# First norm and projection of an adaLN block taken by halves of the tokens, with other places for the sums and splits ahead of them

## The chip, the cores and the metric

The kernel runs on the 8 cores of one Trainium2 chip, one program on all of them, without traffic between cores. The metric is the device time of the slowest core, in microseconds. Core 2b and core 2b+1 work on batch b: each holds all 1024 tokens of its batch and gives out half of them.

## The reference, cut to what matters

```python
mod = (silu(c) @ wmod).reshape(B, 6, 1, E)          # c: 4 x 1024, wmod: 1024 x 6144
sa, ca, ga, sb, cb, gb = mod[:, 0..5]               # ga and gb are kept away from zero
h = layernorm(x) * (1 + ca) + sa                    # x: 4 x 1024 x 1024
x = x + ga * attention(h)                           # 16 heads, causal; q, k, v = h @ W.T
h = layernorm(x) * (1 + cb) + sb
x = x + gb * ffn(h)                                 # linear layer with top-2 of 8 LoRA experts
```

All in float32. The change is in the first line of `h` and in the first pair of heads that is projected from it, with the two vectors `sa` and `ca` of the modulation.

## The kernel before, in words

Everything is written by hand for each engine: five instruction streams (SyncE issues the loads, GpSimd, TensorE, ScalarE, VectorE), ordered by semaphores. Each stream runs in its own written order; an instruction that waits holds up all behind it on its engine.

**Precision.** A matrix product in float32 is made of three products of a fast format: operand = hi + lo, result = hi·hi + hi·lo + lo·hi. So each operand is split: ScalarE copies it to a rounded hi, another engine subtracts (`_lo` tiles). `W_hi`, `W_lo` hold the q, k, v weights of one pair of heads, `hT_hi`, `hT_lo` the transposed, normed tokens (8 feature tiles k of 128 by 1024 tokens).

**First stage (0 to about 91 us), the one that is changed.**

1. SyncE loads 8 token tiles `xn` (128 tokens by 1024), the q and k weights of pair 0, then eight slices `early_w` of 1 MB, one for each feature tile k, into a ring of four; the v weights come behind the second slice, after q's low part is done.
2. VectorE takes `bn_stats` of all 8 token tiles (L875), then one chain of small dependent instructions for all tiles (`norm_statistics`, L148 to L165, and L881). ScalarE normalises 5 tiles (L733), VectorE 3 (L886).
3. VectorE makes the modulation sums for one feature tile after the other (loop at L897): for tile k, eight products of a 128x256 piece with one value of silu(c) for each partition, on two accumulators, and one addition (L906, L909, L916). TensorE sums the partitions with two groups of tiny matmuls against a column of ones (`early_columns`, L525), VectorE copies the columns of tile k to `mod_cols` (L891, L892).
4. For each k: TensorE transposes 8 blocks of `xn` into `psT` (L540), ScalarE applies scale and shift (L742, two halves), copies to `hT_hi` (L746), GpSimd subtracts for `hT_lo` (L410). Then TensorE does the first projection for four units (L557): unit 0 is q of this core's own tokens, units 1 and 2 are k of the own and of the other tokens, unit 3 is v of the own tokens. A unit is 512 tokens, 24 matmuls of 128x512 (8 k by 3 products). hi·hi and hi·lo run first, then lo·hi, which waits for GpSimd.
5. Splits of the first weights: ScalarE W_hi of q and k (L727), GpSimd W_hi of v (L397) and all W_lo (L402). TensorE runs 13 and 4 matmuls of no use (`warm_up`, L566) ahead of the loop.

**Behind it.** `qk_hi`/`qk_lo` (L703, L826, L829) write the q and k of pair 0; SyncE swaps the halves of q by DMA (`swap_q`, L328); the last unit (v of the other tokens, L504) is projected in the meantime. Then eight rounds n = 0 to 7 of attention with 11 slots each: scores (L451), row maximum, exp, transposes, context, and in the gaps the projection of the next pair by a fixed `PLAN`. GpSimd splits the weights of the coming pairs (L397, L402). In round 7, slot 0 covers 18 of the matmuls of the last unit, though `parts_of` gives it 16 of them (`FIRST_V`); slot 1 then starts at 16.

## Time and profile before

| | |
|---|---|
| median of 3 runs | 593.61 us (592.62 to 593.73) |
| the profiled execution's own time | 594.62 us |
| its span (slowest core, core 7) | 592.8 us; the other cores 583.3 to 590.5 us |
| busy over the span | TensorE 518.1 us (87%), VectorE 420.6 (71%), ScalarE 243.2 (41%), GpSimd 169.6 (29%) |
| first matmul of the last unit of pair 0 (L504) on the 8 cores | 82.4 to 85.5 us |
| first scores (L451) on the 8 cores | 88.5 to 91.5 us |
| HBM read, written | 54.57 MB, 2.10 MB |

The span runs from the first to the last instruction of a core. A busy share is a mean over stages that have different limits; what the first stage costs is read from its own stretch. The granted clock is the TensorE clock that the chip gave, as a share of full speed; it has two levels, 1.2 and 2.4 GHz.

### The profile page before, as it was taken

What the parts mean: (1) busy time and instruction counts of PE and PEld (TensorE: products, weight loads), DVE (VectorE), ACT (ScalarE), POOL (GpSimd) and SP (SyncE); (2) the same over time, 40 slices, a digit from 0 to 9 for tenths busy, and PEclk for the clock granted to TensorE, in tenths of its full rate; (3) what the DMA queues carried; (4) which work ended last, traced back from release to release, by engine and by line L of the source; (5) the groups of instructions that cost most, each with busy time, mean ns of one, the idle gap of its engine ahead of it and who ended that gap; (6) DMA issues with size and microseconds to landing.
All of it is one profiled execution on the core that took longest, in us unless ns stands there. A gap on an engine that the chain in (4) does not pass through costs nothing. (4 is left out here: it accounts for less than half of the span.)

```text
span 592.8 us, 7436 instructions; the slowest of 8 cores (583.3 to 592.8 us)
## 1 busy us (share of the span) xinstructions
PE 518.1 (87%) x2723; PEld 431.6 (73%) x2723; DVE 420.6 (71%) x762; ACT 243.2 (41%) x460; POOL 169.6 (29%) x84
## 2 busy tenths in 40 slices
PE   0357796999999999999999999999966978799995
PEld 0246684887788787788788788888745855599995
DVE  4899835866874886785776776585377259978864
ACT  1244353453553453463444445354276144132220
POOL 1343446202502312322222222110059254300220
PEclk9967997999999999999999999999987897899998
DMA  7965206152152242240242142212099050110001
GB/s 241 317 186 206 78 12 202 72 142 72 72 142 72 72 142 70 74 142 36 63 106 105 52 109 102 63 27 90 1 244 339 40 191 41 35 35 2 37 36 71
DMA packets 15141, 61.35 MB, mean 103 GB/s; under 512 B 2176, under 2 KB 2560, under 8 KB 13056
## 3 DMA queue, kind: packets, MB, share of 16 engines
q1 hardware_dynamic: 15104, 60.87, 32.8%
q8 instruction: 22, 0.36, 0.2%
q14 instruction: 15, 0.12, 0.1%
HBM read 54.57 MB, written 2.10 MB: 96 GB/s over the span
## 5 line engine op out<-in xcount | busy, mean ns | idle before, releaser
L504 PE MATMUL psX<-hT_hi,W_hi 128*128 128x512 f32 x280 | 114.6, 409 | 0.7 <-ACT Zs L692 0.7
L504 PE MATMUL psX<-hT_lo,W_hi 128*128 128x512 f32 x281 | 110.6, 394 | 0.0
L504 PE MATMUL psX<-hT_hi,W_lo 128*128 128x512 f32 x281 | 110.5, 393 | 0.0
L397 POOL TENSOR_TENSOR W_hi<-W_in,ones 128x1024 fp32r<-128x1024 f32 x22 | 42.2, 1919 | 218.4 <-PE psX L504 205.3
L669 ACT ACTIVATE PT_hi<-psT 128x512 fp32r<-128x512 f32 (+1 forms) x96 | 47.0, 525 | 67.2 <-PE psT L469 66.8
L469 PE MATMUL psT<-identf,Pb 128*128 128x128 f32 x320 | 50.3, 284 | 15.7 <-DVE Pb L800 9.0
L402 POOL TENSOR_TENSOR W_lo<-W_in,W_hi 128x1024 fp32r<-128x1024 f32 x24 | 57.4, 2395 | 22.7 <-ACT W_hi L727 21.0
L808 DVE TENSOR_TENSOR PT_lo<-psT,PT_hi 128x512 fp32r<-128x512 f32 (+1 forms) x96 | 54.2, 591 | 11.1 <-ACT PT_hi L669 11.1
L504 PEld LDWEIGHTS psX<-hT_hi,W_lo 128*128 128x128 f32 x281 | 52.9, 188 | 11.2
L504 PEld LDWEIGHTS psX<-hT_hi,W_hi 128*128 128x128 f32 x280 | 53.1, 190 | 9.9 <-ACT Zs L692 1.1
L504 PEld LDWEIGHTS psX<-hT_lo,W_hi 128*128 128x128 f32 x281 | 53.2, 189 | 8.9
L790 DVE TENSOR_REDUCE negmax<-psB 128x1 f32<-128x512 f32 (+1 forms) x32 | 30.6, 955 | 36.9 <-PE psB L454 36.6
L469 PEld LDWEIGHTS psT<-identf,Pb 128*128 128x128 f32 x320 | 36.4, 144 | 26.0 <-DVE Pb L800 18.2
L800 DVE TENSOR_SCALAR Pb<-Pb,rinv 128x256 f32<-128x256 f32 (+1 forms) x64 | 54.7, 854 | 0.3
L488 PE MATMUL psPV<-PT_hi,Vs 128*128 128x256 f32 x192 | 48.9, 290 | 2.2 <-DVE Vs L835 2.2
L489 PE MATMUL psPV<-PT_lo,Vs 128*128 128x256 f32 x192 | 46.6, 289 | 0.0
L692 ACT ACTIVATE Zs<-psX 128x512 f32<-128x512 f32 x35 | 20.9, 598 | 62.5 <-PE psX L504 62.5
L488 PEld LDWEIGHTS psPV<-PT_hi,Vs 128*128 128x128 f32 x192 | 38.1, 198 | 5.2 <-issue 3.7
L851 DVE SCALAR_TENSOR_TENSOR mod_acc<-late_w,c_silu,mod_acc 128x1024 f32<-128x1024 f32 x28 | 38.3, 1368 | 1.5 <-DMA late_w<-in_wlate 1.4
L657 ACT ACTIVATE Pb<-psA,negmax 128x256 f32<-128x256 f32 (+1 forms) x32 | 22.1, 690 | 41.3 <-DVE negmax L790 41.3
L790 DVE TENSOR_REDUCE negmax<-psA 128x1 f32<-128x256 f32 (+1 forms) x32 | 21.7, 679 | 24.3 <-PE psA L454 24.2
L489 PEld LDWEIGHTS psPV<-PT_lo,Vs 128*128 128x128 f32 x192 | 38.3, 200 | 0.0
(256 smaller groups left out, 1067.6 us busy)
## 6 DMA issues: line engine op xcount, KB each, us to landing
late_w<-in_wlate SPq DMA_DIRECT2D x32, 512.0 KB, 5.4
W_in<-in_wqkv SPq DMA_DIRECT2D x24, 512.0 KB, 5.5
early_w<-in_wearly SPq DMA_DIRECT2D x8, 1024.0 KB, 7.6
Ww_in<-in_w SPq DMA_DIRECT2D x4, 1160.0 KB, 16.6
xn<-in_x SPq DMA_DIRECT2D x8, 512.0 KB, 10.2
Qx<-Qs SPq DMA_DIRECT2D x16, 256.0 KB, 3.7
Wo_in<-in_wo SPq DMA_DIRECT2D x4, 1024.0 KB, 14.7
xt<-in_x SPq DMA_DIRECT2D x4, 512.0 KB, 11.4
```

The lines of the kernel that those rows point to most:

```text
L397: pool.tensor_tensor(out=W[0][:, part, :, :], in0=W_in[:, n % 2, :, :], in1=ones[:, 0:1].rearrange("p (a b) -> p a b", a=1).broadcast_to([ ...
L402: pool.tensor_tensor(out=W[1][:, part, :, :], in0=W_in[:, n % 2, :, :], in1=W[0][:, part, :, :].bitcast(F32), op=ALU.subtract).then_inc(w_ ...
L469: last = pe.transpose(psT[i % 2][:, t * P:(t + 1) * P], Pb[:, u % 2, (k0 + t) * P:(k0 + t + 1) * P], identf[:, :])
L488: pe.matmul(psPV[:, q], v, hi[:, k, q], start=k == 0, stop=False)
L489: last = pe.matmul(psPV[:, q], v, lo[:, k, q], start=False, stop=k == tiles - 1)
L504: last = pe.matmul(out, weight, moving, start=i == 0, stop=i == ZMM - 1)
L657: act.activation(Pb[:, u % 2, 0:width], psS[u % 2][:, 0:width], ACT.Exp, bias=negmax[:, u:u + 1], accum_out=rowsum[:, u:u + 1]).then_inc(e ...
L669: act.activation(hi[:, k0:k0 + nk, q:q + P], psT[i % 2][:, 0:nk * P].rearrange("p (k q) -> p k q", q=P), ACT.Copy).then_inc(pthi_done, 1)
L790: dve.tensor_reduce(negmax[:, u:u + 1], psS[u % 2][:, 0:key_tiles(u) * P], AX.X, ALU.max, negate=True).then_inc(max_done, 1)
L800: dve.tensor_scalar(Pb[:, u % 2, 0:width], Pb[:, u % 2, 0:width], rinv[:, u:u + 1], None, ALU.mult).then_inc(norm_done, 1)
L808: dve.tensor_tensor(lo[:, k0:k0 + nk, q:q + P], psT[i % 2][:, 0:nk * P].rearrange("p (k q) -> p k q", q=P), hi[:, k0:k0 + nk, q:q + P].bit ...
L851: ins = dve.scalar_tensor_tensor(out=acc[:, :], in0=late_w[:, i % 2, :], scalar=c_silu[:, k:k + 1], in1=acc[:, :], op0=ALU.mult, op1=ALU.add)
```

## The change

- **Order of loads.** Own four token tiles, q weights, then sixteen slices of 512 KB (`early_piece`) in a ring of 8, with k weights behind the second, v weights behind the fourth (into a buffer of their own, `first_v_in`, which is half of `late_w`), the other four token tiles behind the eighth.
- **Norm by halves.** `norm_rows` does `bn_stats`, the chain of statistics and the normalisation for four tiles, own tiles first; ScalarE and VectorE normalise two tiles each. The chain of small instructions is run twice.
- **Modulation sums in three groups of feature tiles** (0 to 3, 4 and 5, 6 and 7) on one accumulator each: 8 instructions of 128x1024, then twice 8 of 128x512. The columns go through TensorE in three groups of 8, 4 and 4 matmuls, and ScalarE copies them, not VectorE.
- **Splits of the first weights.** ScalarE makes all three W_hi, VectorE all three W_lo. GpSimd does no split of pair 0.
- **Sixteen steps instead of eight.** `FIRST_STEPS` is a list of (half, k): own k 0 to 3, other k 0 to 3, own 4, 5, other 4, 5, own 6, 7, other 6, 7. A step transposes 4 blocks, scales and copies 128x512, and projects three units (own half: q, k, v) or one (other half: k). Transposes of step i+2 stand between the hi and lo products of step i. Four buffers `affine` (in `Pb`) instead of two.
- **Other.** One warm-up of 8 matmuls behind the fifth modulation sum. In round 7, slot 0 covers `min(hi, 18)` matmuls, which is 16, so that two matmuls that were run twice are run once.

The host lays the slices out in the new order. The diff, cut to what is new; the old lines are those printed above:

```diff
+EARLY_RING = 8
+NORM_ACT = 2
+WARM_UP = 8
+OWN_HALF, OTHER_HALF = range(2)
+HALF_UNITS = ((0, 1, 3), (2,))
+HIS_FIRST, LO_SECOND = (0, 2), (1,)
+MOD_GROUPS = ((0, 1, 2, 3), (4, 5), (6, 7))
+GROUP_PIECES = (range(0, 8), range(8, 12), range(12, 16))
+FIRST_STEPS = tuple((half, k) for tiles in MOD_GROUPS for half in (OWN_HALF, OTHER_HALF) for k in tiles)
+COLUMNS_BEHIND = {6: 1, 10: 2}
+FIRST_Z = {unit: i + 1 for i, unit in enumerate((*HALF_UNITS[0], *HALF_UNITS[1], 4))}
...
+def z_count(pair, unit):
+    return val(pair, ZUNITS, unit + 1) if pair else FIRST_Z[unit]
...
+        early_w = [nc.alloc_sbuf_tensor_at(f"early_w{i}", [P, E], F32, offset=arena_at + 4 * TT * E + i * 4 * E)
+                   for i in range(EARLY_RING)]
...
+        early_acc = (acc[:, :], late_w[:, 0, 0:HALF], late_w[:, 0, HALF:E])
+        first_v_in = late_w[:, 1, :].rearrange("p (k q) -> p k q", q=P)
+        affine = Pb.rearrange("p a (b q) -> p (a b) q", q=HALF)
...
+        def w_loads(n):
+            return n // 2 + 1 - (n % 2 == 0 and n > 2)
...
+                if pair:
+                    sp.wait_ge(w_ready, max(n - 1, 3))
...
+            def load_early(i):
+                if i >= EARLY_RING:
+                    sp.wait_ge(early_sum, i - EARLY_RING + 1)
+                sp.dma_start(early_w[i % EARLY_RING][:, :], wearly[i, :, :]).then_inc(early_loaded[i % EARLY_RING], 16)
...
+            def load_x(half):
+                for t in range(half * OWN, (half + 1) * OWN):
+                    sp.dma_start(xn[:, t, :], x[t * P:(t + 1) * P, :]).then_inc(x_loaded[t], 16)
+            load_x(OWN_HALF)
             load_w(0, 0)
...
+            for i in GROUP_PIECES[0]:
+                load_early(i)
+                if i == 1:
+                    load_w(0, 1)
+                if i == 3:
+                    sp.dma_start(first_v_in, wqkv[0, 2, :, :, :]).then_inc(first_v_loaded, 16)
+            load_x(OTHER_HALF)
+            for group in (1, 2):
+                for i in GROUP_PIECES[group]:
+                    load_early(i)
...
+            for i in range(len(FIRST_STEPS) - 1):
+                pool.wait_ge(lnhi_done, i + 1)
+                pool.tensor_tensor(out=h_half(1, i), in0=affine[:, i % 4, :], in1=h_half(0, i).bitcast(F32),
...
+            def early_columns(group):
+                pe.wait_ge(early_sum, KT * (group + 1))
+                if group:
+                    pe.wait_ge(mod_ready, 2 * group)
+                for i in range(2 * len(MOD_GROUPS[group])):
+                    last = pe.matmul(psPV[:, i:i + 1], early_acc[group][:, i * P:(i + 1) * P], ones[:, 0:1], start=True,
+                                     stop=True)
...
+            def norm_transposes(i):
+                half, k = FIRST_STEPS[i]
+                if k == 0:
+                    pe.wait_ge(xnorm_act, NORM_ACT * (half + 1))
+                    pe.wait_ge(xnorm_dve, (OWN - NORM_ACT) * (half + 1))
+                if i >= 2:
+                    pe.wait_ge(lnaff_done, i - 1)
+                for t in range(OWN):
+                    last = pe.transpose(psT[i % 2][:, t * P:(t + 1) * P], xn[:, half * OWN + t, k * P:(k + 1) * P],
+                                        identf[:, :])
+                last.then_inc(lnt_done, 1)
+            def first_projection(i, products):
+                half, k = FIRST_STEPS[i]
                 if 0 in products:
...
+                    pe.wait_ge(lnhi_done, i + 1)
+                elif i < len(FIRST_STEPS) - 1:
+                    pe.wait_ge(lnlo_done, i + 1)
...
+                for unit in HALF_UNITS[half]:
+                    if i == 0 and 0 in products:
+                        pe.wait_ge(w_ready, UNIT_OF[unit][0] + 1)
...
-                pe.wait_ge(whi_done, 2)
...
             norm_transposes(0)
+            norm_transposes(1)
+            pe.wait_ge(early_sum, KT - 3)
+            pe.wait_ge(w_ready, 1)
+            warm_up(WARM_UP)
...
+            for i in range(len(FIRST_STEPS)):
+                first_projection(i, HIS_FIRST)
+                if i + 2 < len(FIRST_STEPS):
+                    norm_transposes(i + 2)
+                first_projection(i, LO_SECOND)
+                if i in COLUMNS_BEHIND:
+                    early_columns(COLUMNS_BEHIND[i])
...
-                        covered = LATER_COVER if n else FIRST_COVER
+                        covered = min(hi, LATER_COVER) if n else FIRST_COVER
...
+            def first_w_hi(part, source):
+                act.activation(W[0][:, part, :, :], source, ACT.Copy).then_inc(whi_done, 1)
+            def normalize_rows(half):
+                act.wait_ge(stats_ready, half + 1)
+                for t in range(half * OWN, half * OWN + NORM_ACT):
+                    act.activation(xn[:, t, :], xn[:, t, :], ACT.Identity, bias=shift[:, t:t + 1], scale=rstd[:, t:t + 1]
+                                   ).then_inc(xnorm_act, 1)
+            def mod_columns(group):
+                tiles = MOD_GROUPS[group]
+                own = slice(tiles[0], tiles[-1] + 1)
+                act.wait_ge(early_cols, group + 1)
+                act.activation(mod_cols[:, COL[SA], own], psPV[:, 0:len(tiles)], ACT.Copy).then_inc(mod_ready, 1)
+                act.activation(mod_cols[:, COL[CA], own], psPV[:, len(tiles):2 * len(tiles)], ACT.Identity,
+                               bias=ones[:, 0:1]).then_inc(mod_ready, 1)
+                act.wait_ge(mod_ready, 2 * group + 2)
+            act.wait_ge(w_in[0], 16)
+            first_w_hi(0, W_in[:, 0, :, :])
+            normalize_rows(OWN_HALF)
+            act.wait_ge(w_in[1], 16)
+            first_w_hi(1, W_in[:, 1, :, :])
+            act.wait_ge(first_v_loaded, 16)
+            first_w_hi(2, first_v_in)
+            act.wait_ge(consts_ready, 3)
+            for i, (half, k) in enumerate(FIRST_STEPS):
+                if half == OWN_HALF and k in (0, 4, 6):
+                    mod_columns((0, 4, 6).index(k))
+                if i == 4:
+                    normalize_rows(OTHER_HALF)
+                act.wait_ge(lnt_done, i + 1)
+                if i >= 4:
+                    act.wait_ge(lnlo_done, i - 3)
+                act.activation(affine[:, i % 4, :], psT[i % 2][:, :], ACT.Identity,
+                               bias=mod_cols[:, COL[SA], k:k + 1], scale=mod_cols[:, COL[CA], k:k + 1]
+                               ).then_inc(lnaff_done, 1)
+                act.wait_ge(lnaff_done, i + 1)
+                act.activation(h_half(0, i), affine[:, i % 4, :], ACT.Copy).then_inc(lnhi_done, 1)
...
+            def first_w_lo(part, source):
+                dve.wait_ge(whi_done, part + 1)
+                dve.tensor_tensor(W[1][:, part, :, :], source, W[0][:, part, :, :].bitcast(F32), ALU.subtract
+                                  ).then_inc(w_ready, 1)
+            stat_step = chain_of(stat_chain)
+            def norm_rows(half):
+                tiles = range(half * OWN, (half + 1) * OWN)
+                for t in tiles:
+                    dve.wait_ge(x_loaded[t], 16)
+                    for part in range(2):
+                        last = dve.bn_stats(st[:, t, 2 * part:2 * part + 2, :].rearrange("p a c -> p (a c)"),
+                                            xn[:, t, part * HALF:(part + 1) * HALF])
+                last.then_inc(bn_done, 1)
+                dve.wait_ge(bn_done, half + 1)
+                own = slice(half * OWN, (half + 1) * OWN)
+                norm_statistics(dve, stat_step, OWN, st[:, own, :, :], dm[:, own, :], mean[:, own], rstd[:, own],
+                                var[:, own], hvar[:, own], rtmp[:, own])
+                dve.scalar_tensor_tensor(out=shift[:, own], in0=mean[:, own], scalar=-1.0, in1=rstd[:, own], op0=ALU.mult,
+                                         op1=ALU.mult).then_inc(stats_ready, 1)
+                dve.wait_ge(stats_ready, half + 1)
+                for t in tiles[NORM_ACT:]:
+                    dve.tensor_scalar(xn[:, t, :], xn[:, t, :], mean[:, t:t + 1], rstd[:, t:t + 1], ALU.subtract, ALU.mult
+                                      ).then_inc(xnorm_dve, 1)
+            def early_piece(i):
+                group = 0 if i < 8 else 1 if i < 12 else 2
+                columns = 2 * P * len(MOD_GROUPS[group])
+                rows = E // columns
+                first = (i - GROUP_PIECES[group][0]) * rows
+                dve.wait_ge(early_loaded[i % EARLY_RING], 16 * (i // EARLY_RING + 1))
+                for r in range(rows):
+                    a, k = early_acc[group], first + r
+                    w = early_w[i % EARLY_RING][:, r * columns:(r + 1) * columns]
+                    if k == 0:
+                        ins = dve.tensor_scalar(a, w, c_silu[:, k:k + 1], None, ALU.mult)
+                    else:
+                        dve.wait_ge(early_sum, KT * group + k)
+                        ins = dve.scalar_tensor_tensor(out=a, in0=w, scalar=c_silu[:, k:k + 1], in1=a, op0=ALU.mult,
+                                                       op1=ALU.add)
+                    ins.then_inc(early_sum, 1)
+            norm_rows(OWN_HALF)
             dve.wait_ge(silu_ready, 1)
```

## Rows read from the trace of the kernel before

**Rows 1.** Core 7, busy time by stage; from:to, length, each engine, granted clock, DMA.
```profile
43.00:85.50 42.50, 35.71 (x170) 29.54 (x170) 32.17 (x67) 18.20 (x22) 16.49 (x8) 0.88 0.30 104
91.50:592.80 501.30, 464.96 (x2494) 388.60 (x2494) 351.29 (x622) 209.40 (x420) 135.25 (x60) 0.97 0.29 91
```

**Rows 2.** Timeline of the loop over feature tiles: start, length, engine, line.
```profile
42.00 2.55 POOL L410 TENSOR_TENSOR hT_lo<-Pb,hT_hi 128x1024 fp32r<-128x1024 f32 x1 [6.96 <-ACT hT_hi L746]
42.23 2.60 DVE L909 SCALAR_TENSOR_TENSOR mod_acc<-early_w,c_silu,mod_acc 128x256 f32<-128x256 f32 x1
...
45.00 1.45 ACT L742 ACTIVATE Pb<-psT,mod_cols 128x512 f32<-128x512 f32 x2 [3.08 <-DVE mod_cols L892]
```

**Rows 3.** Busy time by stage during the loads; the last two columns are DMA share, GB/s.
```profile
10.00:20.00 10.00, 0.00 (x0) 0.00 (x0) 7.11 (x12) 0.00 (x0) 0.00 (x0) 1.00 0.99 317
20.00:30.00 10.00, 5.50 (x13) 4.03 (x13) 9.35 (x23) 3.52 (x4) 4.68 (x2) 1.00 0.92 323
```

**Rows 4.** Timeline of statistics and splits, 17 to 31 us.
```profile
17.92 2.55 DVE L875 BATCH_NORM_STATS2 st<-xn 128x6 f32<-128x512 f32 x4 [0.98 <-DMA xn<-in_x]
20.50 0.20 DVE L148 TENSOR_REDUCE mean<-st 128x8 f32<-128x32 f32 x1
...
21.85 1.06 ACT L727 ACTIVATE W_hi<-W_in 128x1024 fp32r<-128x1024 f32 x1 [19.27 <-DMA W_in<-in_wqkv]
...
23.06 4.68 POOL L402 TENSOR_TENSOR W_lo<-W_in,W_hi 128x1024 fp32r<-128x1024 f32 x2 [20.96 <-ACT W_hi L727]
...
23.22 2.21 DVE L164 TENSOR_TENSOR rtmp<-rtmp,hvar 128x8 f32<-128x8 f32 x1
25.47 2.29 DVE L165 SCALAR_TENSOR_TENSOR rstd<-rtmp,rstd 128x8 f32<-128x8 f32 x1
...
28.60 2.26 DVE L886 TENSOR_SCALAR xn<-xn,mean,rstd 128x1024 f32<-128x1024 f32 x3
...
30.14 2.46 POOL L397 TENSOR_TENSOR W_hi<-W_in,ones 128x1024 fp32r<-128x1024 f32 x1 [2.41 <-DMA W_in<-in_wqkv]
```

**Rows 5.** Groups of instructions (busy us, mean ns) and one line's durations (min/median/max ns).
```profile
L733 ACT ACTIVATE xn<-xn,shift,rstd 128x1024 f32<-128x1024 f32 x5 | 5.8, 1231 | 4.5 <-DVE shift L881 4.5
...
L746 ACT ACTIVATE hT_hi<-Pb 128x1024 fp32r<-128x1024 f32 x8 | 8.5, 1059 | 0.3
...
L851 DVE SCALAR_TENSOR_TENSOR mod_acc<-late_w,c_silu,mod_acc x28: 1269/1276/3048, 101.4 to 450.9; 128x1024 f32<-128x1024 f32 x28
```

**Rows 6.** TensorE's timeline at either level of its clock.
```profile
55.80 1.91 PE L540 MATMUL psT<-identf,xn 128*128 128x128 f32 x8
...
57.93 0.63 PE L557 MATMUL psX<-hT_hi,W_lo 128*128 128x512 f32 x1
58.36 0.63 PE L557 MATMUL psB<-hT_hi,W_hi 128*128 128x512 f32 x1
...
61.84 1.04 PE L540 MATMUL psT<-identf,xn 128*128 128x128 f32 x8
...
62.94 0.39 PE L557 MATMUL psX<-hT_hi,W_lo 128*128 128x512 f32 x1
63.17 0.40 PE L557 MATMUL psB<-hT_hi,W_hi 128*128 128x512 f32 x1
```

**Rows 7.** Timeline of the hand-over from the first projection to the first scores.
```profile
85.04 1.21 ACT L703 ACTIVATE Qs<-psX 64x512 fp32r<-64x512 f32 x2 [2.62 <-PE psX L557]
85.15 1.89 POOL L397 TENSOR_TENSOR W_hi<-W_in,ones 128x1024 fp32r<-128x1024 f32 x1 [5.57 <-PE psX L557]
...
85.52 0.39 PE L504 MATMUL psT<-hT_hi,W_hi 128*128 128x512 f32 x1
85.67 1.41 DVE L826 SCALAR_TENSOR_TENSOR Qs<-psX,Qs 64x512 fp32r<-64x512 f32 x2 [1.99 <-ACT Qs L703]
...
91.48 0.35 PE L451 MATMUL psA<-Ks,Qs 128*128 128x256 f32 x1 [1.27 <-issue]
```

**Rows 8.** Costliest groups of the page: later projections of one product kind.
```profile
L504 PE MATMUL psX<-hT_lo,W_hi 128*128 128x512 f32 x281 | 110.6, 394 | 0.0
```

More of the change, by code:

```diff
@@ L680, in copy_z @@
             def copy_z(pair, unit):
-                act.wait_ge(z_done, val(pair, ZUNITS, unit + 1))
+                act.wait_ge(z_done, z_count(pair, unit))
                 if unit == 0:
@@ L699, in qk_hi @@
                 else:
[L700 removed]
+                    act.wait_ge(z_done, z_count(0, unit))
                 for head in range(2):
```

165 lines of the change are left out of this document (30 added, 135 removed).

## The prediction

> **What bounds the kernel now.** I read the stretches of the slowest core first. Behind the first scores (91.5 us) TensorE is busy for 465.0 of 501.3 us at a granted clock of 0.97, and apart from two matmuls nothing of the change lies there. In the loop over feature tiles, 43.0 to 85.5, it is busy for 35.7 of 42.5 us at 0.88 [rows 1]. What that loop needs at full clock is less: matmuls of 128x512 start 0.23 us apart and eight transposes take some 0.8 to 1.0, so 96 x 0.23 + 64 x 0.10 = 28.5 us; at half clock they start 0.43 apart and eight transposes take 1.9 [rows 6]. So 14 us of the 42.5 are waits and half clock.
>
> The timeline of the loop shows whom it waits for. ScalarE's scale and shift wait for the columns of the modulation, and VectorE's sums behind these lose time to GpSimd: a sum that started at 42.23, 0.23 behind a subtraction of 2.55 us on GpSimd, took 2.60 us and ended with it [rows 2]. The same is seen in the statistics: two instructions on 8 numbers for each partition took 2.21 and 2.29 us beside two GpSimd splits that took 4.68 together [rows 4]. Ahead of the loop the DMA is full (317 and 323 GB/s, rows 3), and it brings all eight token tiles first; statistics begin at 20.5 and the loop could not begin before 33.
>
> **The change as a schedule.** I lay it out from the loads, on core 7. MB are 10^6 bytes; a slice of 512 KB is 0.52 MB.
>
> *Own tiles.* Tiles seven and eight arrive by 17.9 and about 19.2 [rows 4]. Four tiles are 2.10 MB less, at 317 GB/s [rows 3] 6.6 us, so the fourth is there at 12.6. `bn_stats` of one tile takes 1.28 (2.55 for two): 13.9. The chain ran from 20.50 to 28.60, less 2 x 2.1 of blocking: 3.9 us [rows 4], which I take as it is, since its instructions are short at any width and GpSimd has no work then: 17.8. VectorE normalises two tiles (2.26 for three): 19.3. ScalarE's two take 1.15 each (5.8 for five, rows 5) and are covered. The first W_lo is two inputs of 128x1024; nearest is the late sum of that size, 1.28 [rows 5]: 20.6.
>
> *First group.* One product at 0.75, seven sums at 1.28 and two W_lo make 12.3: 32.9. The loads bind no harder: the last slice ends at 7.86 MB from the start. The q weights, at 4.72 MB before, arrived at 21.85, which gives 21.85 + 3.14/0.317 = 31.8; the v weights, at just 7.86 MB, arrived at 30.14 [rows 4]. Eight column matmuls at half clock (like transposes, 0.24 each) 1.9, two tiny ScalarE copies 0.5, scale and shift 0.75 (1.45 for two, rows 2), copy to hi 0.6 (half of 1.06, rows 5) with hand-overs: the first matmul at 36.9 against 43.0 now.
>
> *Steps 0 to 2.* A step of the own half is 9 matmuls and 4 transposes: 2.5 us at full clock, 4.8 at half. I take the first at half, since TensorE stood for some 2 us before it: 41.5, then 44.0, and the hi products of step 2 until 45.4. There the transposes of step 4 wait, with the lo products of step 2 and all of step 3 queued behind them.
>
> *Other half.* The last tile is at 9.96 MB: 21.85 + 5.24/0.317 = 38.4 or 30.14 + 2.10/0.323 = 36.6; I take 37.5. `bn_stats` 38.8, chain 3.9 without GpSimd. Its subtractions are now 1.2 to 1.3 us long (half of 2.55), one for each step; those that fall into the chain cost it from 0 to 3 x 1.27. I take 1.9: 44.6. Two tiles each on ScalarE and VectorE, one GpSimd piece between: 47.3. TensorE stands 1.9 us. `bn_stats` beside GpSimd is in no row; if it is blocked, one piece more, 1.3 us. By the Trainium skill (SBUF — State Buffer, Who interferes with whom) a VectorE instruction with one SBUF input outside its two-port modes does not contend with GpSimd; by this the 1.3 would fall away, and no row here shows it.
>
> *Second group.* Eight instructions of 128x512: 0.4 + 7 x 0.69 (between half of 1.28 and the whole; I take half with a fixed part) = 5.2 us, with three to four GpSimd pieces among them: 57.0. TensorE would be there at 54.7: rest of steps 2 and 3 3.6 us (50.9), steps 4 to 6 at the pace of ScalarE, 1.35 to 1.4 each. So a second stall of 2.3. Columns and copies: 58.4; hi of step 8 at 59.8.
>
> *Third group.* Steps 8, 9 and 10: 2.5 + 2.5 + 1.1: 65.9. Sums by 66.5 to 67, columns 67.5, step 12 can start at 69.4; 2 x 2.5 + 1.1 + 0.5: 76.0. A collision comes on top. The own half is now complete two steps before the end, so GpSimd starts the split of pair 1 at 74.1 (it waited for unit 0 before too, rows 7), 1.9 us long, and the last lo product of VectorE, two SBUF inputs, stands behind it: 76.0 + 0.65. Last lo matmuls 76.9, against 85.5.
>
> *Clock.* After the second stall I add 1.5 us for matmuls at half clock; the bounds are 0 and about 4 (all of steps 8 and 9 at half, 2 x 2.3). That makes 78.4.
>
> *Hand-over.* VectorE's low part of q began at 85.67 and scores at 91.48, 5.8 later [rows 7], set by the swap of q over DMA. It now begins as soon as the last lo is made: 76.7 + 1.5 = 78.2, scores at 84.0. ScalarE's q copies are earlier still. Gain 7.5 us. The loads of pair 1's weights, issued before the swap, are in by about 54 and are hidden.
>
> *Round 7.* The plan asks for 280 later matmuls of each product and the page counts 281 of lo·hi [rows 8]. Two repeated ones go, 0 to 0.46 us; I take 0.3, since TensorE waits little there.
>
> Sum: 7.5 + 0.3 = 7.8 us. The profiled execution took 594.62 us around a span of 592.8; the span becomes 585.0. The median of the runs, 593.61, is 1.0 below that execution, and 593.6 - 7.8 = 585.8. The three runs lie within 1.1 us, so 0.2% (1.2 us) is about what a measurement of this kernel can tell from no change.
>
> Costed at nothing: ScalarE's W_hi (hidden while VectorE sums; 1.06 each if not), the ring of 8 (first refill waits for a sum at 21), four buffers instead of two, z order. The copies of the columns move to ScalarE, where they stand ahead of step 8 and 12 and cost 0.5 each, counted.
>
> **Rivals.**
>
> *A, forecast*: gain 5 to 11 us, 582.6 to 588.6. The spread is the loads (±1), blocking (±2) and clock (-1.5 to +2.5). Chance 0.60.
>
> *B, cheaper*: little blocking, since VectorE's small instructions slip between GpSimd's pieces, and no half clock after the stalls. Then 1.5 of clock, 1.9 of the chain and 1 of the collision come back: gain 12, 581.6. For it: pieces half as long, and the clock stayed at 1.0 over the other stretches. Against it: each piece that met VectorE so far blocked it to its end. Chance 0.16.
>
> *C, VectorE becomes the bound*: of GpSimd's 15 pieces, 11 fall between 44 and 70. If each blocks in full, 14 us against about 8 in my sum, 6 more, all on the path since groups two and three are waited for: gain 2, 591.6. Against it: a short piece is met by a running sum and waits itself. Chance 0.11.
>
> *D, slower*: TensorE stays at half clock. The change cuts bursts of 12 matmuls into 6 and 3, or 2 and 1, with waits between them. 96 x 0.43 + 64 x 0.24 = 56.6 us from 36.9 end at 93.5, 8 later than now: about 602. It decides from the point where the stage runs more than a third of its 28.5 us of work at half clock beyond what I counted. Against it: the present loop, waits and all, was granted 0.88 [rows 1]. The Trainium skill (TensorE: Matmul & The Clock Gate, HAM oscillation) tells of a loop whose compute is shorter than the wait for its next part, and which falls back to the low clock in each round; by this rule the steps of the other half, one unit each, would suffer most. The trace agrees only in part: matmuls at 57.9 ran at half clock and those at 62.9 at full, in the same loop [rows 6]. Chance 0.07.
>
> *E, given back*: scores start earlier, but the first rounds wait for something that didn't move. I find none: weights and late slices are issued behind the swap and move with it. 593.6. Chance 0.06, with partial forms that end within 0.2%.
>
> **Numbers.** Faster by over 0.2%: A, B and most of C, 0.86. Same 0.06. Slower: D and the tail of C, 0.08. The range 580.5 to 590.5 holds A (0.60), B (0.14 of it) and part of C.
>
> **What will show it.** First real matmul at 37 (loads and first group). A stall of about 2 us at 45 (other half), one of about 2 at 55, a short one at 66. Statistics of the other half 5 to 6 us long, not 3.9. The last W_lo-like instruction of VectorE blocked beside GpSimd near 75. L504 first at 77 to 79, scores at 84. The rest, 501 us behind the first scores, unchanged. The prediction is wrong if the last token tile comes after 40, if the stalls are over 4 us each, or if the granted clock of 37 to 77 is below 0.75.

## The result, and the profile after

| | before | changed |
|---|---|---|
| median of 6 runs each | 593.64 us (592.62 to 604.28) | 585.56 us (584.39 to 585.68) |
| ratio of the times, 95% interval | | 0.9865 [0.9852, 0.9879] |
| span of the slowest core | 592.8 (core 7) | 584.4 (core 0) |
| mean over the 8 cores: first real matmul of the loop | 42.67 | 37.76 |
| first L504 matmul (L538 in the new numbering) | 83.82 | 76.85 |
| first scores | 89.83 | 82.37 |
| from first scores to the end | 497.97 | 499.38 |

The change makes the kernel 8.1 us faster; 7.8 were forecast, 585.8 us against 585.56. Behind the first scores nothing moved within the scatter: single cores lie between 494 and 501 us in both kernels. In many runs of the experiments one pair or more of the cores was granted a lower clock than the others (0.93 to 0.95 of full speed against 0.95 to 0.98, in a few runs some 0.80) and took 8 to 10 us longer (some 45 at 0.80), whatever the kernel; medians and ratios below still hold such runs, a run or core without it is called undisturbed, and I read the experiments by stages, as means over the cores, beside the times of their undisturbed runs.

The busy time by stage, core 0 (the slowest), from first real matmul to first L538 and from first scores to the end; columns as in [rows 1]:

```profile
39.70:78.30 38.60, 34.26 (x168) 26.98 (x169) 25.93 (x36) 25.24 (x39) 24.58 (x17) 1.00 0.27 94
83.80:584.40 500.60, 464.60 (x2492) 388.46 (x2492) 350.13 (x622) 209.32 (x420) 133.52 (x60) 0.97 0.28 91
```

The loop takes 38.6 instead of 42.5 us at a granted clock of 1.00 (0.93 on core 7) against 0.88. These are two different cores; as a mean over all eight the loop went from 41.2 to 39.1 us, so of the 7.5 us at the first scores 4.9 lie ahead of the loop, 2.1 in it and 0.5 in the hand-over behind it. The column is coarse: step 0 runs at half clock on both cores by the durations of its matmuls (below), and these decide. TensorE is still not full in the loop: a stall and the pace of ScalarE are left. The second row is the one of before but for two matmuls.

VectorE, core 0, ahead of the loop and through the second statistics (start, length, line; in brackets the wait ahead of it and its cause):

```profile
20.60 1.22 DVE L926 TENSOR_TENSOR W_lo<-W_in,W_hi 128x1024 fp32r<-128x1024 f32 x1
21.73 0.75 DVE L962 TENSOR_SCALAR mod_acc<-early_w,c_silu 128x1024 f32<-128x1024 f32 x1
22.60 4.07 DVE L965 SCALAR_TENSOR_TENSOR mod_acc<-early_w,c_silu,mod_acc 128x1024 f32<-128x1024 f32 x3
...
31.45 2.67 DVE L965 SCALAR_TENSOR_TENSOR mod_acc<-early_w,c_silu,mod_acc 128x1024 f32<-128x1024 f32 x2
34.03 4.84 DVE L936 BATCH_NORM_STATS2 st<-xn 128x6 f32<-128x512 f32 x8
...
40.02 1.02 DVE L171 TENSOR_SCALAR hvar<-rtmp 128x4 f32<-128x4 f32 x1
...
41.15 1.21 DVE L174 TENSOR_SCALAR rtmp<-var 128x4 int32<-128x4 int32 x1
...
44.56 2.51 DVE L948 TENSOR_SCALAR xn<-xn,mean,rstd 128x1024 f32<-128x1024 f32 x2
46.99 0.47 DVE L962 TENSOR_SCALAR late_w<-early_w,c_silu 128x512 f32<-128x512 f32 x1
47.50 7.41 DVE L965 SCALAR_TENSOR_TENSOR late_w<-early_w,c_silu,late_w 128x512 f32<-128x512 f32 x7
```

No row from 20.6 on has a bracket: VectorE bounds this stretch and the loads bind nowhere on this core, as the plan had it. (On cores 1 to 6 `bn_stats` of the other half waited 0.2 to 0.7 us for a token tile.) The two instructions on four numbers, L171 and L174, show the blocking of [rows 4] again, since GpSimd is at work in 39.73 to 42.33:

```profile
39.73 2.60 POOL L444 TENSOR_TENSOR hT_lo<-Pb,hT_hi 128x512 fp32r<-128x512 f32 x2 [37.64 <-ACT hT_hi L798]
45.04 1.48 POOL L444 TENSOR_TENSOR hT_lo<-Pb,hT_hi 128x512 fp32r<-128x512 f32 x1 [2.71 <-ACT hT_hi L798]
...
56.65 3.17 POOL L444 TENSOR_TENSOR hT_lo<-Pb,hT_hi 128x512 fp32r<-128x512 f32 x2 [0.20 <-ACT hT_hi L798]
61.40 3.47 POOL L444 TENSOR_TENSOR hT_lo<-Pb,hT_hi 128x512 fp32r<-128x512 f32 x2 [1.58 <-ACT hT_hi L798]
...
75.49 1.90 POOL L433 TENSOR_TENSOR W_hi<-W_in,ones 128x1024 fp32r<-128x1024 f32 x1
```

A piece that meets no sum takes some 1.3 us (2.60 for two); beside VectorE's work one takes 1.48 to 1.83, and in pairs 1.6 to 1.7 each. TensorE, core 0:

```profile
34.17 3.58 PE L562 MATMUL psPV<-ones,mod_acc 128*128 128x1 f32 x16 [1.33 <-DVE mod_acc L965]
39.70 0.79 PE L594 MATMUL psX<-hT_hi,W_hi 128*128 128x512 f32 x1 [1.95 <-ACT hT_hi L798]
40.29 0.63 PE L594 MATMUL psX<-hT_hi,W_lo 128*128 128x512 f32 x1
...
44.55 0.39 PE L594 MATMUL psX<-hT_hi,W_hi 128*128 128x512 f32 x1
...
50.33 0.66 PE L576 MATMUL psT<-identf,xn 128*128 128x128 f32 x4 [1.73 <-ACT xn L765]
50.74 0.47 PE L594 MATMUL psX<-hT_lo,W_hi 128*128 128x512 f32 x1
...
77.99 0.50 PE L594 MATMUL psB<-hT_lo,W_hi 128*128 128x512 f32 x1 [0.61 <-DVE hT_lo L984]
78.33 0.40 PE L538 MATMUL psT<-hT_hi,W_hi 128*128 128x512 f32 x1
...
83.78 0.36 PE L485 MATMUL psA<-Ks,Qs 128*128 128x256 f32 x1 [0.72 <-issue]
...
90.58 0.44 PE L503 MATMUL psT<-identf,Pb 128*128 128x128 f32 x2 [3.43 <-DVE Pb L852]
```

Step 0 is at half clock (0.63 a matmul), from 44.55 the clock is full (0.39) and stays so behind the stall of 1.73 us. This holds for seven of the eight cores; core 6 ran six more matmuls at 0.63 to 0.79 from 67.02 on, and its stretch from first matmul to scores is 46.1 us, where the others took 44.1 to 44.7. The last row is a wait that the forecast did not have, behind the first scores. VectorE shows its cause, and the last lo product that was blocked:

```profile
76.61 1.32 DVE L984 TENSOR_TENSOR hT_lo<-Pb,hT_hi 128x512 fp32r<-128x512 f32 x1 [11.20 <-ACT hT_hi L798]
...
88.86 0.75 DVE L901 TENSOR_SCALAR mod_acc<-late_w,c_silu 128x1024 f32<-128x1024 f32 x1 [4.01 <-DMA late_w<-in_wlate]
```

A sum of the later modulation waits 4.01 us for its slice, which SyncE requests behind the swap of q; the softmax of the first unit is queued behind it. Before, the same wait stood on core 7 with 2.87 us. Over the eight cores it was 1.6 to 3.2 us before (mean 2.2) and is 1.6 to 4.2 now (mean 3.2). It costs more than its length, since TensorE then runs at half clock for a while, on core 0:

```profile
95.30 0.78 PE L538 MATMUL psX<-hT_hi,W_hi 128*128 128x512 f32 x1
95.87 0.63 PE L538 MATMUL psX<-hT_lo,W_hi 128*128 128x512 f32 x1
```

Of the page, the line that answers to [rows 8] lost its one record:

```profile
L538 PE MATMUL psX<-hT_lo,W_hi 128*128 128x512 f32 x280 | 110.7, 395 | 0.0
```

### The profile page after: what moved, and what is told of

The parts are those of the page before. It is cut to its first block and busy times, and to the rows that moved or that the text cites. A ratio compares the mean times of both kernels' runs of the same rounds, so it can differ in the third digit from the quotient of the medians.

```text
span 584.4 us, 7414 instructions; the slowest of 8 cores (577.4 to 584.4 us)
## 1 busy us (share of the span) xinstructions
PE 512.9 (88%) x2712; PEld 426.6 (73%) x2712; DVE 409.3 (70%) x722; ACT 245.7 (42%) x474; POOL 165.0 (28%) x88
## 5 line engine op out<-in xcount | busy, mean ns | idle before, releaser
L538 PE MATMUL psX<-hT_hi,W_hi 128*128 128x512 f32 x280 | 115.0, 411 | 0.7 <-ACT Zs L726 0.7
L538 PE MATMUL psX<-hT_lo,W_hi 128*128 128x512 f32 x280 | 110.7, 395 | 0.0
L538 PE MATMUL psX<-hT_hi,W_lo 128*128 128x512 f32 x280 | 110.5, 395 | 0.0
L433 POOL TENSOR_TENSOR W_hi<-W_in,ones 128x1024 fp32r<-128x1024 f32 x21 | 39.8, 1894 | 212.9 <-PE psX L538 205.9
L538 PEld LDWEIGHTS psX<-hT_hi,W_lo 128*128 128x128 f32 x280 | 53.0, 189 | 11.3
L538 PEld LDWEIGHTS psX<-hT_hi,W_hi 128*128 128x128 f32 x280 | 53.4, 191 | 10.0 <-ACT Zs L726 1.1
L538 PEld LDWEIGHTS psX<-hT_lo,W_hi 128*128 128x128 f32 x280 | 53.3, 190 | 8.9
L852 DVE TENSOR_SCALAR Pb<-Pb,rinv 128x256 f32<-128x256 f32 (+1 forms) x64 | 52.6, 821 | 0.3
L438 POOL TENSOR_TENSOR W_lo<-W_in,W_hi 128x1024 fp32r<-128x1024 f32 x21 | 50.6, 2410 | 1.6
L691 ACT ACTIVATE Pb<-psA,negmax 128x256 f32<-128x256 f32 (+1 forms) x32 | 22.1, 692 | 41.7 <-DVE negmax L842 41.7
L523 PEld LDWEIGHTS psPV<-PT_lo,Vs 128*128 128x128 f32 x192 | 37.8, 197 | 0.0
```

The source lines that it names most:

```text
L433: pool.tensor_tensor(out=W[0][:, part, :, :], in0=W_in[:, n % 2, :, :], in1=ones[:, 0:1].rearrange("p (a b) -> p a b", a=1).broadcast_to([ ...
L438: pool.tensor_tensor(out=W[1][:, part, :, :], in0=W_in[:, n % 2, :, :], in1=W[0][:, part, :, :].bitcast(F32), op=ALU.subtract).then_inc(w_ ...
L523: last = pe.matmul(psPV[:, q], v, lo[:, k, q], start=False, stop=k == tiles - 1)
L538: last = pe.matmul(out, weight, moving, start=i == 0, stop=i == ZMM - 1)
L691: act.activation(Pb[:, u % 2, 0:width], psS[u % 2][:, 0:width], ACT.Exp, bias=negmax[:, u:u + 1], accum_out=rowsum[:, u:u + 1]).then_inc(e ...
L852: dve.tensor_scalar(Pb[:, u % 2, 0:width], Pb[:, u % 2, 0:width], rinv[:, u:u + 1], None, ALU.mult).then_inc(norm_done, 1)
```

## The experiments

Two theories stood at first. One: 7.5 us at the scores come from the order of the loads together with the splits taken off GpSimd. The other: from the half clock and the waits inside the loop. The order of the loads and the splits were each undone alone; for the loop the half clock and the wait before step 4 were attacked, while the halves and the three groups of sums were left as they are in every version.

**All token tiles first.**

```diff
@@ SyncE
             load_x(OWN_HALF)
+            load_x(OTHER_HALF)
...
-            load_x(OTHER_HALF)
```

> The changed kernel, but all eight token tiles are loaded first, as before the change; the rest is untouched. Theory (the order of loads is a part of the gain): the q weights and the slices of the modulation come 2.10 MB later, at 317 GB/s 6.6 us. The eighth slice then ends at 9.96 MB, at 36.6 to 38.4 us by the two arrivals that the prediction used, and the first sum group at about 38.8 instead of 32.9 to 34.0. First matmul of the projection and first scores 4 to 6 us later, 590 us. Rival (VectorE's sums have so much to do that the loads have slack): the group ends at most 2 us later, 586 to 587.5 us.

Measured: 591.34 us, ratio to before 0.9963 [0.9923, 1.0003]; the six undisturbed runs took 590.0 to 591.6. The first matmul stood at 43.06, scores at 87.23, 4.9 us later than with the change. VectorE of core 0 now waits for data in this stretch, which it did not in the changed kernel:

```profile
21.50 1.23 DVE L926 TENSOR_TENSOR W_lo<-W_in,W_hi 128x1024 fp32r<-128x1024 f32 x1 [2.63 <-ACT W_hi L760]
...
24.15 1.28 DVE L965 SCALAR_TENSOR_TENSOR mod_acc<-early_w,c_silu,mod_acc 128x1024 f32<-128x1024 f32 x1 [0.52 <-DMA early_w<-in_wearly]
...
26.70 1.28 DVE L965 SCALAR_TENSOR_TENSOR mod_acc<-early_w,c_silu,mod_acc 128x1024 f32<-128x1024 f32 x1 [1.27 <-DMA early_w<-in_wearly]
```

The sums end at 37.8 instead of 34.1. The order of loads is worth 4.9 us at the scores.

**The first W_lo on GpSimd again.**

```diff
@@ GpSimd
+            for part, source in enumerate((W_in[:, 0, :, :], W_in[:, 1, :, :], first_v_in)):
+                pool.wait_ge(whi_done, part + 1)
+                pool.tensor_tensor(out=W[1][:, part, :, :], in0=source, in1=W[0][:, part, :, :].bitcast(F32),
+                                   op=ALU.subtract).then_inc(w_ready, 1)
@@ VectorE: the three first_w_lo are taken out
```

> The changed kernel, but GpSimd makes the three W_lo of the first weights, as before the change. Theory (GpSimd's work blocks VectorE's for its whole length): VectorE is spared 3 x 1.22 us but stands 3 x 2.4 us behind GpSimd, so that the first sum group ends up to 3.5 us later; first scores 2 to 3.5 us later, 587.5 to 589 us. Rival (GpSimd's splits fall where VectorE waits anyway, or wait themselves for VectorE's sums): first sum group ends earlier by up to 3.7 us, 582 to 585 us.

Measured: 595.34 us, ratio 1.0008 [0.9971, 1.0046]; scores at 84.99, 2.6 us later. Core 0, VectorE and GpSimd:

```profile
14.94 2.25 DVE L174 TENSOR_SCALAR rtmp<-var 128x4 int32<-128x4 int32 x1
...
21.70 13.41 DVE L969 SCALAR_TENSOR_TENSOR mod_acc<-early_w,c_silu,mod_acc 128x1024 f32<-128x1024 f32 x7
```

```profile
14.82 2.34 POOL L443 TENSOR_TENSOR W_lo<-W_in,W_hi 128x1024 fp32r<-128x1024 f32 x1 [12.73 <-ACT W_hi L764]
22.78 2.41 POOL L443 TENSOR_TENSOR W_lo<-W_in,W_hi 128x1024 fp32r<-128x1024 f32 x1 [5.62 <-ACT W_hi L764]
25.28 3.19 POOL L443 TENSOR_TENSOR W_lo<-late_w,W_hi 128x1024 fp32r<-128x1024 f32 x1
```

Seven sums took 13.41 us; undisturbed they take 4.07 + 2.67 + 2.67 = 9.4. So VectorE lost 4.0 us of its sums to GpSimd where its own three W_lo cost 3 x 1.22 = 3.7. That alone would be near a tie. The rest is the first split, which falls into the chain of statistics of the own tiles: one instruction on four numbers takes 2.25 us instead of 0.17, and as a mean over the cores VectorE ends its two own rows at 21.3 instead of 19.5, 1.8 us later. With 0.8 for the sums that is the 2.6 us at the scores. The time agrees: the median is one of disturbed runs (ten of the twelve), and the two undisturbed ones took 587.67 and 588.62 us, 2 to 3 above the 585.56 of the changed kernel.

What the two undone parts add up to has to be read by stage. Both act ahead of the first real matmul (5.3 us at 43.06 and 2.7 us at 40.47, against 37.76) and leave the stretch from there to the scores alone (44.2 and 44.5 us, 44.6 in the changed kernel, 47.2 before). But the change gained only 4.9 ahead of the first matmul, and 2.5 behind it. If the two add, which no version tested, the rest of the change costs some 3 us ahead of the loop (an argument, not a measurement: before, the loop could begin with the columns of one feature tile, now four tiles are summed first) and gives 2.5 in it.

**A longer warm-up.** 26 matmuls from the second sum on, instead of 8 from the fifth.

> The changed kernel with 26 instead of 8 matmuls of warm-up, begun behind the second instead of the fifth sum, so that TensorE is busy until the columns. Theory (half clock costs the stage): the granted clock is full at the columns (3.6 us for 16 records at half clock become 1.9) and in step 0 (4.8 us become 2.5); ScalarE then reaches its two rows of the other half 3 us earlier (it reached them at 47.9 us, VectorE was done with its own at 47.1), and the stage ends 2 to 3 us earlier: 582.5 to 583.5 us. Rival (VectorE's statistics of the other half, done at 44.5 to 47, end last whatever TensorE does): TensorE stands longer ahead of step 4 and less than 1 us is gained, 584.5 to 585.5 us.

Measured: 592.69 us, ratio 0.9896 [0.9841, 0.995]; four undisturbed runs took 584.8 to 586.7, no gain. Scores at 82.51 against 82.37. On core 0 the warm-up ended at 28.7, TensorE then stood 3.2 us for the sums, and step 0 was at half clock all the same. So this did not test the clock; the version with the clock held, below, does.

**Late slices ahead of the swap**, against the wait at 88.86.

```diff
@@ SyncE
-            swap_q(0)
+            sp.wait_ge(early_cols, len(MOD_GROUPS))
...
+            swap_q(0)
```

> The changed kernel, with the first two late slices (for the modulation vectors of later use) asked for ahead of the swap of q, as soon as the third group of columns is made (about 68 us), instead of behind it. Theory (a wait that the prediction didn't see): VectorE stands 4.0 us at 84.9 for the first late slice, with the next row maximum queued behind it, and TensorE 3.4 us for what follows; both go, and 2 to 3.5 us are gained: 582 to 583.5 us. Rival (the wait turns into another, for the swap or for v): less than 1 us, 584.6 to 585.6 us.

Measured: 587.1 us (586.38 to 588.43), and no run was undisturbed (in the profiled one four cores took 583.0 to 584.9 us at 0.94, the other four 571.4 to 577.9 at 0.98). Core 0, VectorE:

```profile
82.94 0.75 DVE L901 TENSOR_SCALAR mod_acc<-late_w,c_silu 128x1024 f32<-128x1024 f32 x1
```

No wait is left and TensorE's stall of 3.43 us is 0.43. On the undisturbed cores the stretch behind the scores took 489.9 to 494.5 us, mean 492.5, against 499.4 and 497.4 in two profiles of the changed kernel: 5 to 7 us on those cores. This is more than the 3.0 us of the stall. A part of the rest is the clock: between 88 and 110 us all eight cores were granted 1.00, against 0.84 to 0.92 in the changed kernel, and no matmul of L538 there took 0.63 us. Over a longer window, core 0 of the changed kernel and of this version:

```profile
85.00:180.00 95.00, 89.44 (x490) 73.57 (x489) 67.36 (x107) 43.32 (x91) 25.75 (x12) 0.96 0.34 109
85.00:180.00 95.00, 92.15 (x514) 75.73 (x514) 68.41 (x112) 45.94 (x96) 24.29 (x12) 1.00 0.32 95
```

By these rows TensorE did 24 matmuls more in the same 95 us. Run again:

> The changed kernel with the first two late slices ahead of the swap of q, once more, since one die was at a lower clock in all runs of e4_late_first. There the cores of the other die took 492.5 us from the first scores to the end, where the changed kernel took 499.4 and 497.4 as means over the cores. Theory (the wait for the late slice and the half clock behind it cost the changed kernel 5 us): time 579.5 to 581.5 us. Rival (the difference of the dies): 583.5 to 585.5 us.

Measured: 588.24 us, ratio 0.9874 [0.9818, 0.9931]. The undisturbed cores of the profiled run took 570.4 to 579.1 us, but again no run was undisturbed. The stage confirms the wait; what it is worth in time shows in the three versions below that hold this edit and have undisturbed runs.

**The changed kernel again.**

> The changed kernel once more, beside the three that follow. By all theories as before: ratio 0.985 to 0.988 to the kernel before, first scores at 82.4 us as a mean over the cores (80.5 to 84.0), the slowest core's span 582 to 586 us. What it tells is how far one execution's stages scatter.

Measured: 589.46 us, ratio 0.9861 [0.9806, 0.9916], six undisturbed runs at 584.3 to 587.2; scores at 81.80. So a mean over 8 cores repeats within 0.6 us, and the ratio of the result repeats.

**Clock held through the first steps** (with the late slices first): 12 useless matmuls ahead of the columns, 8 between columns and step 0.

```diff
@@ TensorE (warm_up(WARM_UP) now ahead of these)
+            pe.wait_ge(early_sum, KT - 1)
+            warm_up(4)
             early_columns(0)
+            warm_up(8)
```

> The changed kernel with the late slices ahead of the swap (as in the run e4_late_first), and TensorE kept busy up to step 0: 8 idle matmuls behind the fifth sum, 4 behind the seventh, 8 between the columns and step 0. The long warm-up alone left step 0 at half clock, since TensorE stood 3 us ahead of the columns and 2 us behind them. Theory (half clock costs the stage): columns in 1.9 instead of 3.6 us, step 0 in 2.5 instead of 4.8; ScalarE comes to its rows of the other half 3 us earlier than 47.9, and scores start 2 to 3 us before the 81.9 of e4. Rival (VectorE's statistics of the other half end last): ScalarE waits for the statistics instead, less than 1 us is left of it. ScalarE's rows begin 3.4 us behind the statistics now, so the most that can be gained is that.

Measured: 586.84 us, ratio 0.9841 [0.9762, 0.992], two undisturbed runs at 580.50 and 580.67; scores at 82.44, not earlier (81.93 without it). Core 7, TensorE:

```profile
38.27 0.50 PE L594 MATMUL psX<-hT_hi,W_hi 128*128 128x512 f32 x1
38.60 0.39 PE L594 MATMUL psX<-hT_hi,W_lo 128*128 128x512 f32 x1
...
48.97 1.12 PE L576 MATMUL psT<-identf,xn 128*128 128x128 f32 x4 [4.00 <-ACT xn L768]
49.74 0.78 PE L594 MATMUL psX<-hT_lo,W_hi 128*128 128x512 f32 x1
50.31 0.63 PE L594 MATMUL psB<-hT_lo,W_hi 128*128 128x512 f32 x1
```

Step 0 ran at full clock, TensorE came to step 4 earlier, stood 4.00 us instead of 1.73, and ran the next matmuls at half clock. So it went on cores 1, 4 and 7, where ScalarE's rows began 0.03 or 0.04 us behind VectorE's `shift`, that is, waited for the statistics: 46.5 to 46.8 us from first matmul to scores. Cores 0, 3, 5 and 6, where ScalarE did not wait for them, stood 1.71 or 1.72 us, kept the clock, and took 43.0 to 43.2 us, 1.0 less than in the version without this edit (44.2), though on three of the four 5 or 6 matmuls of step 0 still ran at half clock. Core 2 lies between (45.7). Step 0's half clock thus costs some 1 us where the statistics are early, and more than that is lost again where they are late; the mean hides both.

**One row of the other half ahead of step 3 on ScalarE** (with the late slices first):

```diff
@@ ScalarE
-                if i == 4:
-                    normalize_rows(OTHER_HALF)
+                if i in (3, 4):
+                    act.wait_ge(stats_ready, 2)
+                    t = OWN + i - 3
+                    act.activation(xn[:, t, :], xn[:, t, :], ACT.Identity, bias=shift[:, t:t + 1],
+                                   scale=rstd[:, t:t + 1]).then_inc(xnorm_act, 1)
```

> The changed kernel with the late slices ahead of the swap, and ScalarE's first row of the other half normalised ahead of step 3 instead of behind it, where ScalarE stands 1.6 us for the transposes. Theory (what ends last ahead of step 4 is ScalarE's two rows, 47.9 to 50.3 us, not VectorE's, done at 47.1): step 4 and scores 1.0 to 1.2 us earlier than in e4 (81.9 to 80.8). Rival (the row comes too late for the gap and delays step 3 by what it takes, or VectorE's rows end last): 0 to 0.4 us.

Measured: 584.86 us, ratio 0.9781 [0.9737, 0.9826], four undisturbed runs at 580.2 to 582.2. From the first real matmul to the scores it took 44.4 us against 44.15 in the version with the late slices alone: no gain there. ScalarE of core 0:

```profile
45.96 1.25 ACT L791 ACTIVATE xn<-xn,shift,rstd 128x1024 f32<-128x1024 f32 x1 [1.62 <-DVE shift L946]
47.12 0.76 ACT L797 ACTIVATE Pb<-psT,mod_cols 128x512 f32<-128x512 f32 x1
47.91 0.63 ACT L801 ACTIVATE hT_hi<-Pb 128x512 fp32r<-128x512 f32 x1
48.45 1.23 ACT L791 ACTIVATE xn<-xn,shift,rstd 128x1024 f32<-128x1024 f32 x1
```

The first row waits for VectorE's `shift` and pushes step 3 back; the second ends where it would have.

**Both, with the late slices first.**

> Both of the last two edits and the late slices ahead of the swap. If half clock and ScalarE's place are two parts of one wait, the two together gain no more than the larger alone and scores start at 79 to 80; if they are independent, 3.5 us or more. Time 576 to 580 us, against 579 to 581 for the late slices alone.

Measured: 582.32 us (581.96 to 582.45 in its five undisturbed runs), ratio 0.9796 [0.9762, 0.983]. It is faster than both kernels, though its scores start at 84.03, 1.7 later than with the change: seven of eight cores stand 4.05 to 4.23 us before step 4 and run at half clock behind it. Behind the scores it took 493.1 us, 6 less. So its gain is the late slices' alone, and the two edits together are no faster than either one with the late slices (580.50 and 580.67, and 580.2 to 582.2, above). Neither of the two outcomes expected for the scores came. All three versions with the late slices first lie 3 to 5 us below the changed kernel's undisturbed runs (median 585.3 beside them).

**The two matmuls of round 7 run twice again** (`covered = LATER_COVER`).

> The changed kernel with one part undone: in round 7 slot 0 covers 18 matmuls again and two are run twice. Theory of the prediction: 0 to 0.46 us more, 585.6 to 586.1 us, and two matmuls more in the page. Rival (the slot sets a chain of its own): over 1 us.

Measured: 592.0 us, its two undisturbed runs took 585.06 and 585.18, ratio 0.9897 [0.9817, 0.9977]; behind the scores 498.7 against 499.4 and 497.4 in the changed kernel's two profiles. Their price is below what is seen here.

**GpSimd's split of pair 1 held back** until the first projection's other half is done (with late slices first and the row between).

```diff
-                pool.wait_ge(z_done, z_count(pair - 1, LAST_UNIT_OF[part]))
+                pool.wait_ge(z_done, FIRST_Z[2] if (pair, part) == (1, 0) else z_count(pair - 1, LAST_UNIT_OF[part]))
```

> Late slices ahead of the swap, ScalarE's row ahead of step 3, and GpSimd's split of the next pair's q weights held until all units of the first projection but the last are made. Theory (the collision that the prediction costed at 0.65 and more: VectorE's last lo product took 1.3 instead of 0.65 us behind GpSimd): it takes 0.65 us, and scores start 0.6 us earlier than in e7 against its first matmul (44.4 us from first matmul to scores there). Rival (the split is then late for the projection of the next pair): first scores earlier, but the stretch behind them longer by 1 us or more. Time 579 to 581 us.

Measured: 589.78 us, with no undisturbed run. From first matmul to scores 43.7 us against 44.4; this mean is no clean price, as four cores took 42.4 to 42.6, and three, which ran at half clock behind the wait before step 4, 45.3 to 45.4. VectorE of core 0:

```profile
73.80 0.69 DVE L987 TENSOR_TENSOR hT_lo<-Pb,hT_hi 128x512 fp32r<-128x512 f32 x1 [9.11 <-ACT hT_hi L801]
```

0.69 instead of 1.32 us: by this row the collision costs 0.6.

**The kernel before with its late slices ahead of the swap** (behind `mod_ready` 16).

> The kernel before the change, with the one edit of e4: the first two late slices are asked for ahead of the swap of q, once the last modulation columns are made. It tells whether the wait for the late slice was there before the change. VectorE stood 2.9 us for it then, 4.0 in the changed kernel. Theory (an old wait that the change left alone): the stretch from the first scores to the end falls from 498.0 to 493.5 us, time 589 to 590.5 us. Rival (the change made the wait, by putting the accumulators and the v weights into the buffers of the late slices): less than 1 us, 593 us.

Measured: 597.55 us, ratio 1.0013 [0.997, 1.0057]. On the four undisturbed cores of the profiled run the stretch behind the scores took 492.1 to 497.1 us (495.2 to 501.3 on the same cores before), 3.7 less as a mean. Eleven of the twelve runs were disturbed; the one that was not took 589.9 us, where the undisturbed runs of the kernel before beside it took 592.6 to 595.5. One run is thin, but it lies where the theory put it. The wait was old, and a part of it could be had in either kernel.

## Why the prediction was right, step by step

| step | forecast (core 7) | core 7 | core 0 |
|---|---|---|---|
| first real matmul | 36.9 | 36.57 | 39.70 |
| columns of group 1 | 1.9 | 1.95 | 3.58 |
| step 0, step 1 | 4.8, 2.5 | 4.86, 2.88 | 4.85, 2.50 |
| chain of the other half, behind `bn_stats` | 3.9 + 1.9 | 5.9 | 5.6 |
| stall before step 4 | 1.9 | 1.73 | 1.73 |
| stall before step 8 | 2.3 | some 0.6 | some 0.6 |
| half clock behind it | 1.5 | none | none |
| first L538 | 78.4 | 75.70 | 78.33 |
| L538 to scores | 5.6 | 5.5 | 5.5 |

**Order of loads and splits, right.** The forecast laid out VectorE's queue from the loads; it ran without a wait from the first W_lo to the last sum of the first group, on all eight cores. Undoing the order costs 4.9 us, the splits 2.6, together 7.5 of the 7.5 that the mean core gained, but this agreement is no proof that they are all of it: both act ahead of the first matmul, where the gain was 4.9, and the 2.5 behind it belong to neither. The halves and the three groups of sums were not undone at all, so that part has no price of its own.

**Columns, mis-sized on some cores.** The term was "eight column matmuls at half clock (like transposes, 0.24 each) 1.9". The trace holds 16 records for the 8, and they took 1.95 us at full and 3.58 at half clock: a column costs 0.45 at half clock, not 0.24. It added 1.7 us on core 0; the other 1.5 us by which core 0 starts behind core 7 are its sums, which ended at 34.1 and not at 32.6.

**Other half, right in size, by another path.** I had VectorE and ScalarE end its rows together at 47.3. On core 7 VectorE ended at 44.98, since the last token tile was there at least 1.3 us before the 37.5 forecast and no GpSimd piece fell among its rows; the chain took 5.9 us, as forecast. ScalarE ended at 47.53. It did not begin until 45.17, 1.8 us behind `shift`, since steps 2 and 3 of its written order stood ahead, and those followed TensorE's late step 0. The same holds on all eight cores: ScalarE began 0.7 to 3.4 us behind `shift`. The stall came out at 1.73 on both cores. The row that moved ahead of step 3 did not help, and full clock in step 0 helped only where the statistics were early: the rows bind from both sides. I feared that the last token tile would be late, and that `bn_stats` might be blocked by GpSimd; neither came. Core 7 has `bn_stats` beside GpSimd:

```profile
36.21 1.29 DVE L936 BATCH_NORM_STATS2 st<-xn 128x6 f32<-128x512 f32 x2
36.60 2.60 POOL L444 TENSOR_TENSOR hT_lo<-Pb,hT_hi 128x512 fp32r<-128x512 f32 x2 [34.51 <-ACT hT_hi L798]
```

Two of them took 1.29 us, as without GpSimd. Two slips of adding change nothing: 36.9 + 4.8 is 41.7, not 41.5, and three steps of 1.35 behind 50.9 end at 55.0, not 54.7.

**The second stall, the step that failed.** I put it at 2.3 us, "sums end 57.0, TensorE would be there at 54.7", with "three to four GpSimd pieces among them". On core 7 the second group's sums ended at 52.96. They began 2.4 us earlier (above), and took 8.1 us instead of 9.7. Both terms of these 9.7 were off: without a piece a sum of 128x512 took 0.75 us and the next began 0.8 behind its start, some 6.2 for the eight instead of 5.2, but only two sums met a piece and took 1.60 and 1.75, together 1.9 more, where the forecast had 3.5 x 1.27 = 4.4. So both the number of pieces and the price of one, 0.85 to 1.0 instead of 1.3, were too high; TensorE's stall before step 4 held GpSimd's work back too. The other pieces met the third group: on core 0 five of its seven sums took 1.59 to 1.67, and the group took 10.6 us. It ended at 65.4 there and at 64.5 on core 7 (forecast 66.5 to 67), in time for step 12. TensorE meanwhile was paced by ScalarE and GpSimd and was not at step 8 by 54.7: the second group's columns ran at 55.9 on core 7 (58.5 on core 0), and what was left of the stall was 0.6 us. So no half clock followed, and that term of 1.5 fell too. Some 3.2 us together, these were the largest error; it is what rival B said of this place, though its reason (sums that slip between the pieces) was not the one.

**Collision, right.** L984 took 1.32 us beside GpSimd's split of pair 1 (1.31 in the version with the late slices, 0.69 with the split held).

**Why the sum still fitted.** Core 7, for which it was worked out, came 2.8 us earlier to the scores (81.16) than forecast. But the slowest core is now core 0, whose scores stood at 83.78, by its later sums and its columns at half clock. The 3.2 us too many were met by 1.7 of columns and by a slowest core that was another. The forecast of 7.5 at the scores is the mean over the cores to a tenth (89.83 - 82.37); that nearness is in part luck.

**Rivals.** C (VectorE the bound) and D (TensorE kept at half clock) did not come: of the loop's matmuls on core 0 only step 0's ran at half clock, on core 6 six more. The Trainium skill (TensorE: Matmul & The Clock Gate, HAM oscillation) describes the low clock coming back when compute is shorter than the wait for the next part; in this loop the waits behind step 0 were of 1.74 us and less, and the clock stayed full on seven of eight cores; a wait of 4.00 us in the version with the clock held was followed by half clock. By the Trainium skill (SBUF — State Buffer, Who interferes with whom) `bn_stats` with its one input would not be blocked: the trace agrees, by the two rows of core 7 above. E (given back) is seen in one place, the late slice: the wait on core 7 grew from 2.87 to 4.24 us, over the eight cores from 2.2 to 3.2, 1.0 of the 7.5; the mean stretch behind the scores grew by 1.4, which is about its scatter (two profiles of the changed kernel differ by 2.0). The prediction looked for such a wait and found none, since late slices "are issued behind the swap and move with it"; the trace of the kernel before had it already, at 95.41 on core 7. B's reason that the clock stayed at 1.0 over the other stretches was weak from the start: of the two stretches of [rows 3], one has no matmul and the other the warm-up alone.

**Open.** What the halves and the groups are worth alone, ahead of the loop and in it; what the late slices' edit alone gives in an undisturbed run; and why its runs so often had a pair of cores at the lower clock.

## What to carry to other kernels

Write the queue of the engine that bounds a stage as a list with arrival times, and order the loads by when that engine needs each; undoing this order cost 4.9 us. Where a step is joined by two engines, look for the one that reaches it last in its own written order, not only at the durations. When undone parts add up to the whole gain, check by stage that they act where the gain is. Once a stage is shorter, read the first wait behind it in both kernels: the late slice held core 7 up for 2.87 us before and 4.24 after, and moving its request took 5 to 7 us off the stretch on undisturbed cores, the stall and a half clock behind it.

## What the runs showed of the hardware

- A float32 column matmul (128x128 against one column) leaves two records; eight took 3.58 us at half and 1.95 at full clock.
- Instructions of VectorE on four numbers with a single input took 1.02 and 1.21 us instead of 0.17 beside a GpSimd subtraction of 128x512 (1.30), and one took 2.25 beside one of 128x1024 (2.34). `bn_stats` was not held up: two took 1.29 us with GpSimd at work and without.
- A VectorE sum of 128x512 took 0.75 us alone and 1.56 to 1.75 beside such a subtraction.
- GpSimd lost time too: a pair of subtractions of 2.60 us grew to 3.17 and 3.47 beside short sums of VectorE.
- A stall of 1.71 to 1.74 us before step 4 left the clock full on all eight cores (the four transposes behind it took 0.66 us); behind one of 4.00 us they took 1.12 and the matmuls 0.63. Between the two, stalls there of 1.80 and 1.83 us kept the full clock, and behind ones of 1.94, 1.99, 2.24, 2.48 and 2.86 us matmuls ran at 0.63. The length of one wait is not all: core 6 of the changed kernel went to 0.63 at 67.02, behind waits of 0.43 and 0.64 us.
